# A two-layer graph network kernel: VectorE loads its ring offsets without a bounds check at run time

## The chip, the cores and the metric

The kernel runs on one NeuronCore of a Trainium2 chip. The metric is the device time of one launch in microseconds. Three runs of the kernel before took 1104.64 to 1106.66 us, with a median of 1106.3 us. The profile is of one more execution, whose own time was 1105.7 us and whose span (first to last instruction of the program) was 1103.8 us.

## The reference

There are 6250 nodes with 128 features and 100,000 edges sorted by destination. `h` is the layer norm of `x`, cut at zero. Two layers follow, each with its own weights:

```python
msg = (h[src] + edge_feats) @ Wn.T
agg = segment_sum(msg, dst) / maximum(deg, 1)
x = agg + where(iso, h @ Wi.T, h @ Ws.T)   # iso: nodes without an edge
h = where(x >= 0, x, SLOPE * x)
```

The output is the input `x` plus the second layer's `h`. The sum over the edge features is the same in both layers, so the kernel computes it once, in layer 0.

## The kernel before, in words

The edges are cut into groups of 1536, and each group into 12 chunks of 128. The sum over `h[src]` is made in two ways.

For the first groups (34 in layer 0, 43 in layer 1, the "dense" ones) the kernel builds a matrix of counts: how many edges run from each source node to each destination node. A block of 256 destinations then gets its sum as a product of `h`, split into three bfloat16 parts, with the counts (`product`, L1563). The counts are built chunk by chunk, 516 chunks in all. For each batch of four chunks (`HB = 4`) VectorE makes one-hot tables in four steps (`hots`: L1181, twice L1186, L1191). TensorE multiplies the two tables of one chunk into a 128x238 tile in one of two banks (`chunk`, L1495). VectorE adds this tile into a ring of packed integer counters in `space` (`add_counts`, L1213). Where in the ring it is added depends on the chunk's first destination, so the column offset is data: `c_off` holds the offsets, and `load_offsets` (L1196 to L1200) reads the four offsets of a batch into four registers of VectorE's sequencer. `add_counts` uses one as `ds(off, CW)`. ScalarE unpacks finished counts into bfloat16 pieces (L945).

The other groups (32 in layer 0, 23 in layer 1) are "gathered": GpSimd fetches rows of `h` with indirect DMAs (L830), twelve to a full group, into three buffers. TensorE sums the gathered rows and, in layer 0, the edge features of every group by destination (`event_sums`, L1508), ScalarE copies the sums out (L928), TensorE places them in their window (`event_place`, L1530 to L1533) and VectorE adds them to a block's accumulator (L1243, L1246). An event's one-hot tables are made by VectorE too (L1226, L1233). A finished block is multiplied by the weights (L1570 to L1576), with ScalarE (L962, L968) and VectorE (L1289 to L1313) behind it.

All engines walk the same list of ticks, which a planner writes at build time with an assumed cost for each piece of work. One tick holds one chunk while counts are built. The order of each engine's instructions is therefore fixed, and only semaphores tie the engines together. Around the changed lines the order on VectorE is: in each tick first `add_counts` of the chunk before, then event, block and fold work that falls into the tick, and last one of the four steps of `hots` for the next batch. After the fourth step comes `load_offsets` for that batch, and then the `add_counts` of the next tick. TensorE's `chunk(c)` waits for its batch's tables (`k_hot`, set by L1191) and for the counts of chunk c-2 to be added (`k_add`, set by L1213), since the two banks alternate. `add_counts` waits for its matmul (`k_cnt`).

A few more waits are named below. A gathered event's buffer is refilled only after TensorE has summed the event three before it. Layer 1's gathers start once all rows of layer 0 are stored.

Of the kernel before, what the change touches and what calls it, by code (L numbers as in the profile page):

```python
# [6 lines left out]
def gnn_program(nc, x, src, dst, edge_attr, Wn0, Ws0, Wi0, Wn1, Ws1, Wi1, out):  # L7
# [52 lines left out]
    RING = RING_U * UNIT_C  # L60
    HB = 4
# [58 lines left out]
    def chunk_of(i):  # L120
        return CHUNKS * GROUP_ORDER[i // CHUNKS] + i % CHUNKS
# [209 lines left out]
    with ctx:  # L331
        def sb(name, shape, dt=fp32):
            return ctx.enter_context(nc.sbuf_tensor(name, shape, dt))
# [60 lines left out]
        c_off = sb("c_off", [1, CHUNKS * GROUPS], i32)  # L394
# [621 lines left out]
        def _(dve):  # L1016
# [180 lines left out]
            def load_offsets(batch):  # L1197
                c = chunk_of(HB * batch)
                offsets[batch] = nc.values_load_multi_w_load_instructions(
                    c_off[0:1, c:c + HB], engines=[mybir.EngineType.DVE], min_val=0, max_val=RING - 1)[1]  # L1200

            def add_counts(i):

# [114 lines left out]
            with dve.If(mixed_dve == 0):  # L1318
                for layer in range(2):
                    plan = plans[layer]  # L1320
                    batch0 = plan.c0 // HB
                    if not layer:
                        for step in range(4):
                            hots(batch0, step)
                        load_offsets(batch0)
                        dve.wait_ge(s_h0, 16 * STEPS)
                    for t in range(plan.ticks):
# [31 lines left out]
                        if HB * batch < CHUNK0[2] and 0 <= at < plan.n_chunks:  # L1359
                            hots(batch, at % HB)  # L1360
                            if at % HB == HB - 1:
                                load_offsets(batch)
# [308 lines left out]
```

## Time and profile before

| what | value |
|---|---|
| median of 3 runs | 1106.3 us |
| profiled execution, its own time | 1105.7 us |
| its span | 1103.8 us |
| TensorE busy | 921.4 us, 83% |
| VectorE busy | 664.3 us, 60% |
| GpSimd busy | 652.9 us, 59% |
| ScalarE busy | 533.2 us, 48% |
| counting of chunks (L1213) runs | from about 61 to 794 us |

Busy time counts an engine's own instructions. What an engine's sequencer does alone (register operations, assertions, loads into registers, waits on semaphores) is not in it, but a source line's view shows such instructions under the engine's name with a "q" behind it: DVEq is VectorE's sequencer. PE is TensorE's matmul, PEld its load of weights, DVE is VectorE, ACT ScalarE, POOL GpSimd. The idle time before an instruction is given in brackets with what ended it. Where that is "issue", the engine waited for nothing that the profile shows.

### The profile page before, as it was taken

Reading aid. Unit: us, or ns where it says so; the run is one execution under the profiler, and the core shown is the slowest. Engines: PE = TensorE matmul, PEld = TensorE weight load, DVE = VectorE, ACT = ScalarE, POOL = GpSimd, SP = SyncE. Lnnn points to the kernel's source line nnn. Section 1 sums busy time; section 2 is a strip of 40 time slices with the busy share of each in tenths; the row PEclk is TensorE's granted clock in tenths of the full one; section 3 lists DMA queues with packets and bytes.
Section 4 is the critical chain, followed back from the end, with each engine's and each line's share of the span. In section 5 each row is a group of like instructions: output and inputs, shape, how many; then the busy total and the mean of one; then the engine's idle time right before and its main releaser. Section 6 shows DMA issues by size and latency. Waiting matters only on the chain. (4 is left out here: it accounts for less than half of the span.)

```text
span 1103.8 us, 25717 instructions
## 1 busy us (share of the span) xinstructions
PE 921.4 (83%) x8790; PEld 703.1 (64%) x8790; DVE 664.3 (60%) x2150; ACT 533.2 (48%) x535; POOL 652.9 (59%) x652
## 2 busy tenths in 40 slices
PE   2136889898798988979989897297999999999994
PEld 1113657576565665747757575275788888888883
DVE  5988777776867767878777777567522222222214
ACT  6811524444243442445451641862476767666641
POOL 2077777776767566757665000777777777576600
PEclk9985899899898999989989898699999999999998
DMA  5354867877677676788685430422266768576511
GB/s 162 117 160 134 246 190 211 232 222 195 185 207 221 166 229 179 219 233 233 197 229 144 141 101 21 119 61 81 63 172 191 228 183 239 150 229 185 164 48 34
DMA packets 230518, 185.39 MB, mean 168 GB/s; under 512 B 18994, under 2 KB 206962, under 8 KB 230388
## 3 DMA queue, kind: packets, MB, share of 16 engines
q1 hardware_dynamic: 206702, 138.54, 42.9%
q0 software_dynamic: 20480, 41.98, 14.5%
q10 hardware_dynamic: 3206, 3.20, 1.0%
q8 instruction: 74, 1.21, 0.5%
q14 instruction: 56, 0.46, 0.1%
HBM read 143.88 MB, written 39.77 MB: 166 GB/s over the span
## 5 line engine op out<-in xcount | busy, mean ns | idle before, releaser
L830 POOL DMA_INDIRECT rows_space<-h_rows,idx x640 | 645.4, 1008 | 400.2 <-issue 187.1
L1563 PE MATMUL p_all<-x_space,space 128*128 128x256 bf16 x4500 | 578.8, 278 | 22.1 <-ACT x_space L945 13.3
L1563 PEld LDWEIGHTS p_all<-x_space,space 128*128 128x128 bf16 x4500 | 451.0, 101 | 116.0 <-issue 17.6
L945 ACT ACTIVATE x_space<-space 128x2176 bf16<-128x2176 uint8 x180 | 349.7, 1976 | 45.0 <-PE p_all L1563 26.6
L1213 DVE TENSOR_TENSOR space<-space,p_all 128x238 f32 x516 | 203.8, 395 | 158.0 <-PE p_all L1495 121.7
L1495 PE MATMUL p_all<-hot_space 128*128 128x238 bf16 x516 | 191.9, 375 | 107.8 <-DVE space L1213 57.4
L928 ACT ACTIVATE u_sb<-p_all 128x257 f32<-128x257 f32 (+2 forms) x89 | 28.2, 317 | 282.2 <-PE p_all L1508 264.4
L1495 PEld LDWEIGHTS p_all<-hot_space 128*128 128x128 bf16 x516 | 58.5, 114 | 161.2 <-issue 90.5
L1508 PE MATMUL p_all<-rows_space,hot_space 128*32 128x129 f32 (+1 forms) x2844 | 116.0, 299 | 0.9 <-issue 0.2
L1289 DVE SCALAR_TENSOR_TENSOR y<-p_all,met,mean 128x128 f32<-128x128 f32 x100 | 30.3, 344 | 138.3 <-ACT mean L968 138.3
L1508 PEld LDWEIGHTS p_all<-rows_space,hot_space 128*32 128x32 f32 x2844 | 79.2, 118 | 33.4 <-issue 31.9
L1186 DVE TENSOR_TENSOR hot_space<-iota_code,code_tab 128x476 bf16<-128x476 bf16 x258 | 100.4, 389 | 0.0
L1243 DVE TENSOR_TENSOR acc<-acc,p_all 128x160 f32<-128x160 f32 (+6 forms) x132 | 38.2, 296 | 80.7 <-PE p_all L1533 80.7
L962 ACT ACTIVATE hT<-p_all 128x256 f32<-128x256 f32 x50 | 19.1, 381 | 109.4 <-PE p_all L1570 100.2
L968 ACT ACTIVATE mean<-p_all,rdeg 128x128 f32<-128x128 f32 x100 | 31.0, 361 | 82.1 <-PE p_all L1576 72.4
L1576 PE MATMUL p_all<-wsT,hT 128*128 128x256 f32 x200 | 65.2, 411 | 0.0
L956 ACT ACTIVATE space<-space 128x2176 int32<-128x2176 int32 x29 | 57.0, 2012 | 0.5
L1181 DVE TENSOR_TENSOR hot_space<-iota_lane,lane_tab 128x512 bf16<-128x512 bf16 x129 | 53.1, 412 | 2.2 <-issue 2.2
L1191 DVE TENSOR_TENSOR hot_space<-hot_space,val_tab 128x512 bf16<-128x512 bf16 x129 | 53.0, 410 | 0.0
L1226 DVE TENSOR_TENSOR hot_space<-iota,rel 128x384 f32<-128x384 f32 x89 | 48.5, 545 | 0.0
L1575 PE MATMUL p_all<-wnT,agg 128*128 128x128 f32 x200 | 44.0, 304 | 1.9 <-ACT hT L962 1.9
L1575 PEld LDWEIGHTS p_all<-wnT,agg 128*128 128x128 f32 x200 | 34.5, 210 | 6.4 <-ACT hT L962 2.8
(143 smaller groups left out, 542.8 us busy)
## 6 DMA issues: line engine op xcount, KB each, us to landing
rows_space<-in_edge_attr SPq DMA_DIRECT2D x260, 192.0 KB
count_units<-space SPq DMA_DIRECT2D x24, 1088.0 KB
space<-count_units SPq DMA_DIRECT2D x24, 1088.0 KB, 8.7
rows_space<-h_rows,idx POOLq DMA_INDIRECT x640
h_in<-h_rows SPq DMA_DIRECT2D x50, 128.0 KB
e_in<-e_sums SPq DMA_DIRECT2D x50, 128.0 KB
h_rows<-x_space SPq DMA_DIRECT2D x5, 640.0 KB, 3.3
e_sums<-acc SPq DMA_DIRECT2D x25, 128.0 KB, 1.7
```

What stands on the lines that cost most here:

```text
L830: pool.indirect_dma_start(out=to[:, q, :], out_offset=None, in_=h_dram[layer][:, :], in_offset=bass.IndirectOffsetOnAxis(ap=idx[:, s, q:q ...
L945: act.activation(piece_sb[:, n % PIECES, 0:g, half * UNIT_C:(half + 1) * UNIT_C], packed_u8[:, 0:g, at:at + UNIT_C, r], ACT.Copy).then_inc ...
L956: act.activation(packed[:, :, at:at + UNIT_C], packed[:, :, at:at + UNIT_C], ACT.Copy, scale=0.0).then_inc(k_clear, 1)
L1181: dve.tensor_tensor(lane_hot[i][:, :, :], iota_lane[:, :, :], lane_tab[:, c:c + HB].unsqueeze(1).broadcast_to([P, P, HB]), ALU.is_equal).t ...
L1186: dve.tensor_tensor(code_hot[i][:, at, :], iota_code[:, at, :], code_tab[:, c:c + HB].unsqueeze(1).broadcast_to([P, CODES // 2, HB]), ALU. ...
L1191: dve.tensor_tensor(lane_hot[i][:, :, :], lane_hot[i][:, :, :], val_tab[:, c:c + HB].unsqueeze(1).broadcast_to([P, P, HB]), ALU.mult).then ...
L1213: dve.tensor_tensor(into, into, p_cnt[i % 2].rearrange("p (g w) -> p g w", w=CW), ALU.add).then_inc(k_add, 1)
L1495: nc.tensor.matmul(p_cnt[c % 2], lane_hot[i][:, :, k], code_hot[i][:, :, k], start=True, stop=True).then_inc(k_cnt, 1)
L1508: ins = nc.tensor.matmul(p_u[U * j:U * j + U, at:at + width], unit_hot[i][:, k, j, :], table[:, SLOTS * j + k, :], start=(k == 0), stop=(k ...
L1563: ins = nc.tensor.matmul(p_prod[mg % 2], h_parts[:, part, GT * r + g, :], piece_sb[:, n % PIECES, g, :], start=(r == 0 and i == 0), stop=( ...
L1575: nc.tensor.matmul(p_blk[j][:, 0:D], pairs[:, :, j], wnT[:, layer, :], start=True, stop=True)
L1576: ins = nc.tensor.matmul(p_blk[j][:, D:3 * D], hT[:, j, :], wsT[:, layer, :], start=True, stop=True)
```

## The change

```diff
@@ -1197,7 +1197,8 @@
             def load_offsets(batch):
                 c = chunk_of(HB * batch)
                 offsets[batch] = nc.values_load_multi_w_load_instructions(
-                    c_off[0:1, c:c + HB], engines=[mybir.EngineType.DVE], min_val=0, max_val=RING - 1)[1]
+                    c_off[0:1, c:c + HB], engines=[mybir.EngineType.DVE], min_val=0, max_val=RING - 1,
+                    skip_runtime_bounds_check_because="c_off is a first destination modulo RING")[1]
```

## Rows read from the trace of the kernel before

**Rows 1.** The page, its second part: busy tenths in 40 slices, TensorE's clock

```profile
PE   2136889898798988979989897297999999999994
DVE  5988777776867767878777777567522222222214
PEclk9985899899898999989989898699999999999998
```

**Rows 2.** Busy time by stretch: engine busy us (instructions), granted clock, DMA share, GB/s

```profile
core 0: us, PE busy (x) PEld busy (x) DVE busy (x) ACT busy (x) POOL busy (x), PEclk, DMA share, GB/s
0.00:120.00 120.00, 47.24 (x340) 27.37 (x340) 97.23 (x316) 55.62 (x87) 56.65 (x53) 0.83 0.53 153
120.00:605.00 485.00, 431.60 (x4423) 310.25 (x4425) 361.35 (x1227) 198.49 (x200) 335.13 (x333) 0.94 0.73 207
605.00:697.00 92.00, 74.38 (x603) 53.70 (x591) 68.58 (x219) 39.48 (x39) 3.72 (x4) 0.89 0.28 85
697.00:794.00 97.00, 75.57 (x645) 58.82 (x646) 60.36 (x156) 52.55 (x40) 74.75 (x74) 0.88 0.29 80
794.00:1050.00 256.00, 253.30 (x2456) 221.20 (x2455) 61.45 (x187) 173.39 (x148) 180.75 (x188) 1.00 0.67 191
```

**Rows 3.** Waits, 0 to 120 us: engine, line, what ended them; sum, times, longest

```profile
PE p_all L1495 <- DVE hot_space L1191: 22.2, 7, 14.7
PE p_all L1495 <- DVE space L1213: 15.7, 16, 1.7
```

**Rows 4.** Waits, 120 to 605 us

```profile
POOL rows_space L830 <- issue: 96.6, 317, 0.3
DVE space L1213 <- PE p_all L1495: 75.4, 91, 2.1
POOL rows_space L830 <- PE p_all L1508: 50.6, 16, 6.6
...
PE p_all L1495 <- DVE space L1213: 29.5, 34, 3.6
...
DVE space L1213 <- issue: 23.1, 31, 1.7
PE p_all L1495 <- DVE hot_space L1191: 20.4, 22, 2.2
```

**Rows 5.** TensorE's waits, 605 to 697 us

```profile
PE p_all L1495 <- DVE space L1213: 6.2, 12, 1.1
PE p_all L1495 <- DVE hot_space L1191: 3.3, 3, 1.7
```

**Rows 6.** TensorE's waits, 697 to 794 us

```profile
PE p_all L1495 <- DVE space L1213: 6.0, 6, 1.8
PE p_all L1495 <- DVE hot_space L1191: 3.1, 3, 1.3
```

**Rows 7.** Source line L1199: ns min/median/max, first and last start us

```profile
L1199 DVEq FUSED_REGOPS  x516: 183/183/190, 59.8 to 789.2; - x172
L1199 DVEq SEQ_ASSERT  x516: 23/23/23, 60.0 to 789.4; - x172
L1199 DVEq TENSOR_LOAD <-c_off x129: 339/343/1217, 59.4 to 788.0; - x129
```

**Rows 8.** Source line L1213: the same columns

```profile
L1213 DVEq FUSED_REGOPS  x516: 57/64/71, 61.0 to 793.8; - x172
```

**Rows 9.** VectorE in order of time, three batches: start us, us, instruction, idle before

```profile
75.59 0.41 DVE L1191 TENSOR_TENSOR hot_space<-hot_space,val_tab 128x512 bf16<-128x512 bf16 x1
75.93 0.38 DVE L1213 TENSOR_TENSOR space<-space,p_all 128x238 f32 x1
...
302.59 0.41 DVE L1191 TENSOR_TENSOR hot_space<-hot_space,val_tab 128x512 bf16<-128x512 bf16 x1
304.31 0.40 DVE L1213 TENSOR_TENSOR space<-space,p_all 128x238 f32 x1 [1.31 <-issue]
...
788.27 0.42 DVE L1191 TENSOR_TENSOR hot_space<-hot_space,val_tab 128x512 bf16<-128x512 bf16 x1
789.80 0.40 DVE L1213 TENSOR_TENSOR space<-space,p_all 128x238 f32 x1 [1.11 <-PE p_all L1495]
```

**Rows 10.** TensorE in order of time around the second of these batches

```profile
301.81 0.39 PE L1495 MATMUL p_all<-hot_space 128*128 128x238 bf16 x1
```

**Rows 11.** GpSimd's waits, 60 to 270 us

```profile
POOL rows_space L830 <- issue: 47.2, 155, 0.3
```

## The prediction

> **What bounds the kernel now.** I read the page's slices first [rows 1]. The reader is to see two parts. Up to about 790 us TensorE and VectorE are both busy at seven to nine tenths and neither is full; after it VectorE falls to two tenths and TensorE stays at nine. The busy times by stretch say it in numbers [rows 2]: from 794 to 1050 us TensorE works 253.3 of 256 us, so there it is the bound and nothing on VectorE can give time. From 120 to 605 us it works 431.6 of 485 us, VectorE 361.35 and GpSimd 335.1. No engine fills the stretch by busy time alone.
>
> The waits say who holds whom. TensorE's idle time in these 485 us is 53.4 us, and 29.5 + 20.4 = 49.9 us of it is the chunk matmul L1495 waiting for VectorE [rows 4]. VectorE's own idle time is 123.6 us, of which 75.4 + 23.1 us stand in front of L1213 [rows 4]. An engine that makes another wait and is itself 25% idle has a cost that busy time does not count. The view of the changed source line shows it [rows 7]: behind each of the 129 loads VectorE's sequencer runs four pairs of a register operation (183 ns) and an assertion (23 ns). In the timeline, L1191 ends at 303.00 us and L1213 starts at 304.31 [rows 9], although the matmul that L1213 needs, begun at 301.81, ended at 302.20 [rows 10]. So the 1.31 us of idle time are the sequencer's. The last batch shows 1.11 us of the same kind [rows 9]; there the profile names L1495 as what ended the wait, but the row's label alone proves nothing, as the sequencer was at its assertions until 789.4 us in either case [rows 7].
>
> **The change, part by part.** Removed are the 516 assertions and, as I take it, the 516 register operations of L1199 that work out what is asserted. These take 183 ns where the address computation of L1213, a register operation too, takes 64 [rows 7, 8], which fits two comparisons and their conjunction. The loads stay (343 ns median), and so does the address computation.
>
> Time of one batch's checks: the last load starts at 788.0 us and takes about 0.34, and the last assertion starts at 789.4 and takes 0.02 [rows 7], so about 1.1 us, of which 4 x (183 + 23) = 0.82 us is in instructions and the rest between them. For 129 batches that is 142 us of sequencer time. Not all is bare: at 75.59 us L1191 is followed by L1213 with no idle time [rows 9], since VectorE still had longer instructions queued. Over the whole timeline 122 of the 129 batches have idle time right behind L1191, 107.5 us in sum (one from the middle and the last of these are in [rows 9]): 5.2 us before 120, 72.8 from 120 to 605, 16.1 from 605 to 697, 13.4 from 697 to 794. That is what VectorE can win in time of its own. Where it stops being late, the next thing that is late is the matmul. Holding every matmul where it is now, I find about 25 us of the 107.5 in which L1213 would still wait for L1495, so 82 us is VectorE's gain if TensorE does not move.
>
> The other end is TensorE, which sets the time as soon as VectorE is early. It can win only what it now waits for VectorE at L1495. By stretch: 22.2 + 15.7 us before 120, less the one wait of 14.7 us which is the start of counting, leaves 23.2 [rows 3]; then 49.9 [rows 4], 9.5 [rows 5] and 9.1 [rows 6].
>
> The sum takes the smaller of the two in each stretch and a share of it, because part of these waits have other causes (event adds, block work and the splitting of `h` make VectorE late too) and because new small waits appear where two engines with a fixed order and two banks between them come to equal speed. Before 120: 5.2, of which 4. From 120 to 605: 49.9, of which I take four fifths, 40. From 605 to 697: 9.5 x 0.8 = 7.5. From 697 to 794: 9.1 x 0.6 = 5.5, less because there the products wait for ScalarE and for the parts of `h` as well. After 794: nothing is lost and nothing won, as TensorE is full and what comes before it only shifts. Sum 57 us. Against the profiled execution, 1105.7 - 57 = 1048.7; its time is 0.6 us under the median of the runs, so against the median 1049.3. I say 1049.
>
> Ends of the range of this case: no less than half of the TensorE waits, (5.2 + 49.9 + 9.5 + 9.1) / 2 = 37, so 1069; no more than VectorE's 82 us, so 1024. The upper gain exceeds the 73.7 us of TensorE's visible waits. I keep it, since matmuls' ends are modelled and a short stall can hide in a busy figure, and since the granted clock is 0.94 from 120 to 605 and 1.00 where TensorE never waits [rows 2]: fewer waits may give clock back.
>
> One rule speaks against the change; as a mechanism of this kernel it is the third rival below. It stands in the Trainium skill. In Perfetto Trace Analysis, section "DVE / Act Engine Instruction", the sequencer pushes an instruction into a queue and goes on to decode the next while the engine works. By that, 1.1 us of sequencer work would be hidden behind the queued work of VectorE, and the change would be worth nothing; the trace agrees at 75.59 us only, and disagrees in 122 of 129 batches.
>
> **The rivals.**
> *The arithmetic stays.* Only the assertions go. Each pair takes 1.1 / 4 = 0.278 us, of which 0.183 is the register operation; an assertion with the two gaps around it costs about 0.06, so 0.24 a batch, a fifth of the check. Gain 57 x 0.24 / 1.1 = 12, with bounds 8 and 20: about 1094. For it: I infer from durations alone what the register operation does. Against it: 183 against 64 ns [rows 7, 8].
> *Others take over early.* From 60 to 270 us GpSimd issues gathers without a wait for anyone [rows 11], so there it sets its own pace of (335.1 + 96.6) / 333 = 1.30 us each [rows 2, 4], 15.6 us a group, while the planner puts 13 ticks between gathered events; at 5.5 us for four ticks, which is 87 batches in 485 us, 13 ticks take 18 us. With 1 us less a batch they would take 15, less than GpSimd needs. If TensorE then waits for rows up to 270 us, some 12 us of the 40 are lost there and, with the waits on VectorE that stay, half of the rest of the sum: gain about 25 to 35, time 1076. Against it: from 270 us on GpSimd itself waits 50.6 us for buffers [rows 4], so it runs up to three groups ahead.
> *It is hidden anyway.* The sequencer's work lies beside VectorE's queued work, as at 75.59 us, and the idle time in front of L1213 comes from elsewhere and stays. Then nothing is won: within 2 us of 1106. Against it: idle time of 1.31 and 1.11 us behind L1191, with the assertions in it [rows 7, 9], and 49.9 of TensorE's 53.4 idle us are chunk waits [rows 4].
> *Slower.* Faster chunks run into missing gathered rows, and TensorE's many short waits become fewer and long ones, at which its granted clock falls as it stands at 0.89 and 0.88 in the two stretches with solid waits [rows 2]. At clock 0.94 the stretch from 120 to 605 holds 431.6 x 0.94 = 406 us of work at full clock. At 0.80 this takes 507 us, 75 more, against 57 won: 1124. It decides from where the clock passes below 406 / (431.6 + 57) = 0.83. The slices of before show such a level only where TensorE is at three to seven tenths [rows 1].
>
> **How the numbers follow.** The likeliest case has a chance of 0.72, the early takeover 0.14, the arithmetic that stays 0.07, hidden 0.03, slower 0.04. About 0.2% (2 us) is what a measurement of this kernel can tell from no change. Faster is the sum of the first three, 0.93; same 0.03; slower 0.04. The range from 1026 to 1082 holds most of the likeliest case, from near its end to 1069, and the takeover, and leaves out 0.14 for the last three and a little at the low end.
>
> **What would show it.** In the profile after, L1199 has 129 loads and neither of the other two forms; if 516 register operations remain, the first rival is true. The idle time behind L1191 falls from 107.5 to about 25 us. TensorE's waits at L1495 for VectorE fall from 49.9 to 10 or so from 120 to 605 us, and its busy share there rises from 0.89 to 0.96 or more; a takeover by GpSimd would show as waits of L1508 on gathered rows and no idle time of L830 but "issue". From 794 us on, the stretch keeps its length. The prediction is wrong if idle time of VectorE merely moves from L1213 to other lines, or if the granted clock falls under 0.9 in the long stretch.

## The result, and the profile after

The kernel after takes 1088.66 us (median of 4 runs, 1085.64 to 1090.87) against 1105.47 us of the kernel before (4 runs). The ratio is 0.9848, with a 95% interval from 0.9814 to 0.9882. It is faster by 17 us, where 57 were forecast and a range of 1026 to 1082 us was given. The profiled execution took 1086.75 us, its span is 1084.8 us.

The changed line first. Its view in the kernel after has one row where [rows 7] have three:

```profile
L1199 DVEq TENSOR_LOAD <-c_off x129: 337/344/1100, 59.9 to 769.1; - x129
```

Register operations and assertions are both gone, 1032 instructions. The loads now run from 59.9 to 769.1 us, before from 59.4 to 788.0. So all that was won (19 us of span in the profiled executions) was won while chunks are counted. What follows the last load takes 315.8 us in both, as forecast. Within the counting, the 115th load, about where layer 0's chunks end, starts at 673.4 us after and 689.5 before, as I read from the two timelines: 16 us come from layer 0 and 3 from layer 1.

Busy time by stretch of the kernel after, with the stretches moved so that they hold about the same work as those of [rows 2]:

```profile
0.00:120.00 120.00, 48.55 (x355) 28.36 (x356) 99.12 (x322) 57.54 (x88) 57.05 (x51) 0.91 0.55 157
120.00:589.00 469.00, 424.11 (x4387) 308.14 (x4385) 359.37 (x1219) 195.83 (x199) 344.65 (x336) 0.95 0.76 213
589.00:681.00 92.00, 74.38 (x616) 54.61 (x613) 70.48 (x224) 40.18 (x40) 4.09 (x3) 0.89 0.28 85
681.00:775.00 94.00, 76.38 (x645) 59.26 (x646) 60.54 (x156) 51.85 (x39) 72.05 (x73) 0.87 0.29 81
775.00:1031.00 256.00, 253.30 (x2456) 221.11 (x2454) 61.85 (x187) 173.42 (x148) 181.49 (x190) 1.00 0.68 191
```

The long stretch became shorter by 16 us, from 485 to 469. TensorE is busy 90% of it (89% before) and VectorE 77% (75%). The granted clock is 0.95 where it was 0.94. So both engines still have idle time there, TensorE 45 us and VectorE 110.

The waits from 0 to 120 us, and then from 120 to 605 us, where [rows 3] and [rows 4] had those of before:

```profile
PE p_all L1496 <- DVE hot_space L1191: 22.2, 7, 14.8
PE p_all L1496 <- DVE space L1214: 13.9, 14, 1.7
```

```profile
DVE space L1214 <- PE p_all L1496: 76.7, 107, 2.3
POOL rows_space L830 <- PE p_all L1509: 23.4, 11, 6.6
PE p_all L1496 <- DVE hot_space L1191: 24.5, 21, 2.9
PE p_all L1496 <- DVE space L1214: 19.0, 15, 4.9
DVE space L1214 <- issue: 1.3, 3, 0.7
```

All lines behind the change have moved down by one: L1496 is the chunk matmul, L1214 the addition of its counts. VectorE's idle time put down to "issue" fell from 23.1 to 1.3 us, but what it waits for TensorE did not fall (75.4 and 76.7 us). TensorE's waits for added counts fell from 29.5 to 19.0; its waits for tables (L1191) did not fall, they are 24.5 us against 20.4. These 485 us hold some 16 us more of the work than before; from 120 to 589 us the four waits between the engines are 74.8 (VectorE for TensorE), 23.4 (GpSimd), 22.8 (tables) and 19.0 (added counts), which says the same.

To see where the idle time went I sorted the idle time in front of each addition by the chunk's place in its batch, from the timelines, for chunks 24 to 455 (95 to 691 us before, 93 to 675 after). Place 3 is the addition that stands right behind L1191 and the load.

| chunks 24 to 455, us | before | after |
|---|---|---|
| time they take | 596.5 | 581.8 |
| VectorE idle ahead of additions, places 0, 1, 2, 3 | 8.8, 8.0, 17.6, 92.3 | 34.1, 16.4, 24.3, 25.7 |
| VectorE idle elsewhere | 23.6 | 33.4 |
| TensorE idle ahead of chunk matmuls, places 0, 1, 2, 3 | 27.5, 9.6, 17.0, 15.3 | 29.9, 0.1, 14.6, 16.7 |

At place 3 VectorE lost 66.6 us of idle time. At the other places and elsewhere it gained 50.1 us (6.8 of them in waits for two DMA results, of `e_sums` and `e_in`). The rest, 16.5, is about what the stage became shorter (14.7). TensorE lost much idle time at one place only: place 1, 9.6 us to 0.1. Its busy time in the same chunks (columns as in [rows 2]), before and then after:

```profile
94.78:691.25 596.47, 522.24 (x5148) 373.00 (x5147) 446.16 (x1504) 240.98 (x242) 354.88 (x351) 0.92 0.66 189
92.78:674.55 581.77, 516.81 (x5148) 373.22 (x5147) 447.93 (x1505) 240.24 (x242) 366.38 (x354) 0.93 0.68 194
```

One batch of the kernel before shows the wait at place 1, and beside it one of the kind that stayed. VectorE's two rows come first, then TensorE's:

```profile
572.41 0.41 DVE L1191 TENSOR_TENSOR hot_space<-hot_space,val_tab 128x512 bf16<-128x512 bf16 x1
574.33 0.40 DVE L1213 TENSOR_TENSOR space<-space,p_all 128x238 f32 x1 [1.50 <-issue]
572.89 0.38 PE L1495 MATMUL p_all<-hot_space 128*128 128x238 bf16 x1 [1.95 <-DVE hot_space L1191]
...
574.88 0.37 PE L1495 MATMUL p_all<-hot_space 128*128 128x238 bf16 x1 [1.17 <-DVE space L1213]
```

The tables are ready at 572.82 and the matmul of place 0 starts at once; its wait of 1.95 us was over before this batch's checks could matter. The checks then hold up the addition until 574.33, and the matmul of place 1 waits 1.17 us for it.

A few microseconds of the kernel after show how the remaining idle time comes about. VectorE in order of time:

```profile
550.75 0.41 DVE L1214 TENSOR_TENSOR space<-space,p_all 128x238 f32 x1 [0.41 <-PE p_all L1496]
...
552.30 0.41 DVE L1214 TENSOR_TENSOR space<-space,p_all 128x238 f32 x1 [0.39 <-PE p_all L1496]
552.62 0.48 DVE L1244 TENSOR_TENSOR acc<-acc,p_all 128x320 f32<-128x320 f32 x1
553.02 0.30 DVE L1247 TENSOR_TENSOR acc_d<-acc_d,p_all 1x160 f32<-1x160 f32 x1
553.25 0.41 DVE L1191 TENSOR_TENSOR hot_space<-hot_space,val_tab 128x512 bf16<-128x512 bf16 x1
```

TensorE in the same microseconds:

```profile
550.23 0.37 PE L1496 MATMUL p_all<-hot_space 128*128 128x238 bf16 x1
550.42 0.62 PE L1564 MATMUL p_all<-x_space,space 128*128 128x256 bf16 x4
550.88 0.44 PE L1531 MATMUL p_all<-place,u_sb 128*128 128x160 f32 x2
551.25 0.23 PE L1532 MATMUL p_all<-place,u_sb 128*1 128x160 bf16 x1
551.41 0.54 PE L1534 MATMUL p_all<-place,u_sb 128*128 128x160 f32 x2
551.78 0.37 PE L1496 MATMUL p_all<-hot_space 128*128 128x238 bf16 x1
...
553.71 0.39 PE L1496 MATMUL p_all<-hot_space 128*128 128x238 bf16 x1 [1.13 <-DVE hot_space L1191]
```

The matmul at 551.78 stands in the written order behind four product matmuls and the placing of an event, so VectorE waits 0.39 us for it. Then VectorE makes the last table step at 553.25, and TensorE, which had nothing else in its order, waits 1.13 us for that. First one engine waits for the other, then the other way round. TensorE's wait at 553.71 is put down to VectorE, and no check is anywhere near it: VectorE was late by its waits for TensorE and by the additions of the tick. The Trainium skill ("TensorE: Matmul & The Clock Gate", section "Step-by-step: what each phase is for") says that TensorE's queue can pull a load of weights ahead, while matmuls keep their program order. The rows agree: the matmul of 551.78 follows the event's matmuls, which it does not need.

### The profile page after: what moved, and what is told of

Its sections match the earlier page's. It is cut to its first block and busy times, and to the rows that moved or that the text cites. A ratio compares the mean times of both kernels' runs of the same rounds, so it can differ in the third digit from the quotient of the medians.

```text
span 1084.8 us, 24685 instructions
## 1 busy us (share of the span) xinstructions
PE 916.0 (84%) x8790; PEld 703.2 (65%) x8790; DVE 666.7 (61%) x2150; ACT 532.5 (49%) x535; POOL 661.2 (61%) x652
## 5 line engine op out<-in xcount | busy, mean ns | idle before, releaser
L830 POOL DMA_INDIRECT rows_space<-h_rows,idx x640 | 653.7, 1021 | 372.9 <-issue 188.3
L1214 DVE TENSOR_TENSOR space<-space,p_all 128x238 f32 x516 | 204.1, 396 | 127.3 <-PE p_all L1496 117.3
L1496 PE MATMUL p_all<-hot_space 128*128 128x238 bf16 x516 | 192.0, 376 | 95.4 <-DVE hot_space L1191 51.4
L1496 PEld LDWEIGHTS p_all<-hot_space 128*128 128x128 bf16 x516 | 58.6, 114 | 142.4 <-issue 71.3
L968 ACT ACTIVATE mean<-p_all,rdeg 128x128 f32<-128x128 f32 x100 | 31.1, 362 | 83.5 <-PE p_all L1577 71.2
L1181 DVE TENSOR_TENSOR hot_space<-iota_lane,lane_tab 128x512 bf16<-128x512 bf16 x129 | 52.9, 410 | 1.6 <-issue 1.6
L1191 DVE TENSOR_TENSOR hot_space<-hot_space,val_tab 128x512 bf16<-128x512 bf16 x129 | 53.3, 413 | 0.0
L1576 PE MATMUL p_all<-wnT,agg 128*128 128x128 f32 x200 | 43.5, 301 | 1.9 <-ACT hT L962 1.9
```

The lines of the kernel that those rows point to most:

```text
L830: pool.indirect_dma_start(out=to[:, q, :], out_offset=None, in_=h_dram[layer][:, :], in_offset=bass.IndirectOffsetOnAxis(ap=idx[:, s, q:q ...
L1181: dve.tensor_tensor(lane_hot[i][:, :, :], iota_lane[:, :, :], lane_tab[:, c:c + HB].unsqueeze(1).broadcast_to([P, P, HB]), ALU.is_equal).t ...
L1191: dve.tensor_tensor(lane_hot[i][:, :, :], lane_hot[i][:, :, :], val_tab[:, c:c + HB].unsqueeze(1).broadcast_to([P, P, HB]), ALU.mult).then ...
L1214: dve.tensor_tensor(into, into, p_cnt[i % 2].rearrange("p (g w) -> p g w", w=CW), ALU.add).then_inc(k_add, 1)
L1496: nc.tensor.matmul(p_cnt[c % 2], lane_hot[i][:, :, k], code_hot[i][:, :, k], start=True, stop=True).then_inc(k_cnt, 1)
L1576: nc.tensor.matmul(p_blk[j][:, 0:D], pairs[:, :, j], wnT[:, layer, :], start=True, stop=True)
```

## The experiments

Three theories were named. Theory P (place): a delay on VectorE costs by what stands behind it and by how much work of TensorE lies beside it. Theory A (amount): a fixed, small share of any time of VectorE is paid. Theory G: GpSimd's gathers take over once the checks are gone. Times below are medians; the kernel before took 1105.32, 1105.95 and 1104.36 us in the three sets of runs. Intervals are of the ratio to the kernel before.

**e1 and e2: the load, without and with its checks, moved behind L1181.** One edit, made in the kernel after (e1) and in the kernel before (e2):

```diff
-                            if at % HB == HB - 1:
+                            if at % HB == 0:
                                 load_offsets(batch)
```

> The kernel after, with the load of the offsets moved three ticks forward: behind L1181, the first of the four table steps, not behind L1191, the last. It is the control for the next run. Both theories: the load alone (0.34 us a batch) is hidden, so within 4 us of the kernel after (1088.7).

> The kernel before, its checks kept, with the load and its checks moved behind L1181. Theory P (place): before, the checks stood behind L1191, when TensorE already had the tables it waits for, so only the add of chunk 4k-1 was late, and TensorE worked meanwhile. Behind L1181 the same 1.1 us delay L1191 as well, and TensorE waits for it: the checks then cost 25 to 50 us against e1, a time of 1115 to 1140. Theory A (amount): the 107 us of idle time cost 17 because VectorE has spare time in most batches, wherever they stand: 15 to 20 us against e1, a time of 1104 to 1109. Theory G (GpSimd's gathers take over up to 300 us): the same as A.

Measured: e1 1088.6 us (0.9816 to 0.9864), e2 1112.56 us (1.0044 to 1.0086). e1 came out as all named it. The same checks cost 24 us here and 17 at their old place, so place matters, but 24 is just under the 25 that P named as its least, and e2's time just under its 1115; A and G (20 at most) are further off. P's reason missed too: it named TensorE's waits for tables, and these are 48.8 us in e1 and 51.1 in e2. The better evidence is where TensorE waits. At the old place the checks stand ahead of the addition of chunk 4k-1, and the wait they add is TensorE's at place 1, the matmul that reuses that chunk's tile (0.1 to 9.6 us). Here they stand ahead of the addition of chunk 4k, and the wait they add is at place 2: by the same count over chunks 24 to 455, TensorE's idle time at places 0, 1, 2, 3 is 27.4, 0.1, 16.8, 17.2 in e1 and 30.0, 0.1, 27.5, 15.9 in e2. The wait moved by one chunk with the checks. The row for added counts among TensorE's waits over the whole span, first in e1 and then in e2:

```profile
PE p_all L1496 <- DVE space L1214: 45.8, 41, 4.6
```

```profile
PE p_all L1495 <- DVE space L1213: 60.1, 55, 2.8
```

**e3: load and checks twice, at the place of before.**

```diff
                             if at % HB == HB - 1:
                                 load_offsets(batch)
+                                load_offsets(batch)
```

> The kernel before, with each batch's offsets loaded and checked twice, one behind the other, at the place of before: 1.1 us of checks and 0.34 us of load more a batch, 186 us of sequencer time in sum. Theory P: the first 1.1 us lay beside work of TensorE that was free to run, a second one finds that cover used up and stands mostly bare, so it costs 70 to 150 us, far more than the 17 of the first. Theory A: in proportion, 17 to 25 us. Theory G: up to 300 us little, behind it as P, so 40 to 90 us.

Measured: 1249.01 us (1.1277 to 1.1329). The first dose costs 17 us, the second 144. P's range held it; A and G are out. The view of the source line and TensorE's waits in e3:

```profile
L1199 DVEq FUSED_REGOPS  x1028: 183/183/190, 59.5 to 932.8; - x172
L1199 DVEq SEQ_ASSERT  x1028: 23/23/23, 59.7 to 933.1; - x172
L1199 DVEq TENSOR_LOAD <-c_off x257: 337/342/1148, 59.0 to 931.6; - x129
```

```profile
PE p_all L1496 <- DVE space L1213: 165.1, 151, 3.4
PE p_all L1496 <- DVE hot_space L1191: 49.0, 37, 14.7
```

TensorE's waits for added counts are 165.1 us in this kernel, 57.4 in the kernel before and 42.5 in the kernel after. Its waits for tables are 49.0, 48.9 and 51.4. The checks act through the first row alone.

```diff
+                for k in range(4):
+                    nc.s_assert_within(offsets[batch][k % HB], 0, RING - 1)
```

> The kernel after, with four lighter checks behind each unchecked load: one register operation (a single comparison) and one assertion for each offset. If a light check takes 0.15 to 0.25 us, this is 0.6 to 1.0 us a batch, less than the 1.1 of before. Theory P (part of the sequencer's time is covered by TensorE's work and the cost rises steeply only above the amount of before): 3 to 10 us over the kernel after, 1092 to 1099. Theory A (in proportion to the time behind the load): 9 to 15 us, 1098 to 1104.

> As e5, but each offset checked twice, eight light checks a batch and no second load: 1.2 to 2.0 us a batch. Theory P: the part above 1.1 us stands almost bare, 0.1 to 0.9 us times 129, less some, on top of the 17: 1110 to 1190. Theory A: in proportion, 18 to 31 us over the kernel after, 1107 to 1120.

Measured: e5 1092.2 us (0.9853 to 0.9893), e6 1099.12 us (0.9912 to 0.9952). e5 lies at the low end of P's range and below A's; e6 lies below both, so it decides nothing between them. The doses came out smaller than named: a light check is an ALU operation of 43 ns and an assertion of 23, and e6 has 516 ALU operations and 1032 assertions, not 1032 of each. The median time from the end of the load to the last assertion is 0.53 us a batch in e5 and 0.75 in e6. With the kernels of one place only, the table is this (idle times for chunks 24 to 455):

| kernel | checks, us a batch | time, us | chunks 24 to 455 | VectorE idle, place 3 | TensorE idle, place 1 |
|---|---|---|---|---|---|
| after | 0 | 1088.7 | 581.8 | 25.7 | 0.1 |
| e5 | 0.53 | 1092.2 | 587.5 | 44.3 | 1.6 |
| e6 | 0.75 | 1099.1 | 590.2 | 60.9 | 4.7 |
| before | 1.11 | 1105.5 | 596.5 | 92.3 | 9.6 |
| e3 | 2.59 (with a load) | 1249.0 | 719.2 | 251.6 | 105.4 |

Over 129 batches the first 1.11 us are 143 us of VectorE's sequencer and cost 17, an eighth. The next 1.48 us are 191 and cost 144, three quarters. The last column climbs in the same way: slowly at first, then almost in step. Single differences between the first four rows (3.5, 6.9, 6.4 us) are near what the runs scatter by, so no finer curve is read from them.

**e7 and e8: less work for TensorE, with and without the checks.** The third part of `h` is left out of the products:

```diff
                     g, part = i // 3, i % 3
+                    if part == 2 and i < size - 1:
+                        continue
```

> The kernel before without the third of the three parts of h in the products (all but the last of these matmuls are left out, so the output is less exact): 1500 of 4500 matmuls of 109 ns go, 60 us of TensorE's work while chunks are counted and 70 after it. The order of everything else stays. Theory P: with less of TensorE's work in the ticks VectorE is the bound and little covers the checks, so the counting gives back only 5 to 20 of the 60 us: 1015 to 1035 with the 70 of the end. Theory A: most of the 60 come back in both kernels of this pair, 975 to 995 here.

> The kernel after with the same matmuls left out. The difference to e7 is what the checks cost where TensorE has less to do. Theory P: 45 to 80 us, since the cover is gone. Theory A: 15 to 20 us, as in the full kernels. Theory G (gathers): 15 to 30 us, as the gathers' pace then holds both kernels in the first 300 us.

Measured: e7 1042.8 us (0.9408 to 0.9469), e8 1012.41 us (0.9125 to 0.9167). The checks cost 30 us in this pair and 17 in the full kernels. So TensorE's products do cover part of them, but P's 45 to 80 was too much, and e7 lies above both windows named for it. A's 20 at most is out, and 30 is the upper end of what G named, so G has to be judged by where the waits are. The counts for chunks 24 to 455 say the same without the end of the kernel: 611 product matmuls fewer take 17.4 us off with the checks (596.5 to 579.1) and 32.0 without them (581.8 to 549.8). At 109 ns each (the median from one start to the next) they are 67 us of TensorE's time; a quarter of it comes back while the checks are there, half when they are gone. So the checks cost 29.3 us in these chunks. TensorE's idle time at place 1 is 16.7 us in e7 and 0.1 in e8. The rest is mostly in its busy time, which is 10 us longer in e7 for the same instructions at the same granted clock (first e7, then e8):

```profile
95.16:674.31 579.15, 470.94 (x4537) 312.54 (x4536) 444.34 (x1504) 241.09 (x242) 361.14 (x351) 0.90 0.69 194
92.67:642.52 549.85, 460.84 (x4537) 314.93 (x4536) 443.25 (x1505) 240.25 (x242) 370.65 (x354) 0.90 0.72 205
```

GpSimd's gathers did enter, but in layer 1, and with the checks too (22.6 us in e7). This row of e8 is for the whole span:

```profile
PE p_all L1509 <- DMA rows_space<-h_rows,idx: 26.9, 12, 4.9
```

Up to 740 us only one of these 12 waits falls, of 0.5 us, and the full kernels, before and after, have no such row. So theory G, as a reason of the 40 us that failed to come, is out. Gathers were nearer than before, though: from the end of a group's gathers to TensorE's first use of them there were 12 to 13 us for the first five groups before, and 6 to 10 after.

**e4 and e9: tables one batch further ahead, without and with the checks.** A third set of tables lies in the space of `lo_all`, which nothing needs by then:

```diff
+        third = lo_all[:, :, :].rearrange("p q s -> p (q s)")
+        lane_hot.append(third[:, 0:LANE_W]...)
+        code_hot.append(third[:, LANE_W:LANE_W + CODE_W]...)
...
-                c, i = chunk_of(HB * batch), batch % 2
+                c, i = chunk_of(HB * batch), batch % 3
...
-                    at_least(dve, k_cnt, HB * (batch - 1))
+                    at_least(dve, k_cnt, HB * (batch - 2))
...
-                            hots(batch, at % HB)
+                            if HB * (batch + 1) < CHUNK0[2]:
+                                hots(batch + 1, at % HB)
```

> The kernel after, with a third set of one-hot tables (in the space of lo_all, which is free by then) and the tables made one batch further ahead, so that TensorE never waits for L1191. Theory P, in its wider form (each engine waits for the other because neither may run ahead by more than a tick or two): TensorE's 29.9 us of waits for tables go, and half or more of them are time, 1060 to 1075. Theory A: VectorE's idle time is spare time and does not set the pace, so within 5 us of 1089. Theory G: nothing is won before 300 us; 5 to 12 us after it.

> e4 with the checks of before. The difference to e4 is what the checks cost when TensorE has its tables a batch ahead. Theory P: the reuse of the two count tiles (the add of chunk 4k-1, on which the matmul of chunk 4k+1 waits) carries the cost, and it is there still; with more lead TensorE is nearer to the next limit, so 17 to 30 us, 1097 to 1110. If the tables' wait (L1191) had carried the cost of the checks, it would now be gone: 0 to 8 us, 1080 to 1088.

Measured: e4 1079.95 us (0.9747 to 0.9798), e9 1104.7 us (0.9981 to 1.0006). e4 is the fastest kernel that computes everything, 9 us under the kernel after. P had said 15 to 30 less and A at most 5, so both missed. The 9 us lie in G's window (5 to 12), but G wanted them after 300 us for want of gathered rows, and the kernel after has no wait for rows in any stretch. TensorE's waits in e4 show why it was less:

```profile
PE p_all L1501 <- DVE space L1217: 74.3, 79, 5.0
PE p_all L1501 <- DVE hot_space L1194: 14.8, 1, 14.8
```

The waits for tables are gone but for the start, 51.4 us down to 14.8. Those for added counts grew from 42.5 to 74.3. TensorE reached the next limit, the two count tiles. With the checks (e9) the third set of tables is worth nothing, and the checks cost 25 us. P had named 17 to 30. So the tables' wait was not what carried them. The reuse of the tiles was, as P said: by the count over chunks 24 to 455, TensorE's idle time at place 1 is 25.6 us in e9 and 9.2 in e4, 16.4 of the 24.4 us by which these chunks differ.

**e10, e12 and e11: other work of VectorE shortened.** In e10 (from the kernel after) and e12 (from the kernel before) only 16 of the 128 lanes are scaled:

```diff
-                    dve.tensor_tensor(lane_hot[i][:, :, :], lane_hot[i][:, :, :],
+                    dve.tensor_tensor(lane_hot[i][:, 0:16, :], lane_hot[i][:, 0:16, :],
```

> The kernel after with L1191 cut to an eighth of its table (16 of 128 lanes are scaled, so most counts are not weighted by their field). That takes some 0.25 us a batch, 32 us in sum, from VectorE just in front of the signal on which TensorE waits for its tables. Theory P (place): VectorE's time in front of that signal is worth more than time behind it: half or more comes back, 15 to 30 us, 1059 to 1074. Theory A (a share of 17 in 142 or of 17 in 107, wherever): 4 to 6 us, 1083 to 1085.

> e10 with the checks of before. The difference to e10 is what the checks cost when VectorE has 0.25 us a batch less to do elsewhere. If what matters is how far VectorE as a whole lags behind TensorE, they cost less than 17: 8 to 14 us. If they cost by the one wait behind them alone, 15 to 20 us as before.

In e11 (from the kernel after) the degree sums are not added:

```diff
-                    if kind != 'H':
-                        into = acc_d[:, slot, c0:c1]
-                        ins = dve.tensor_tensor(into, into, p_d[:, off:off + c1 - c0], ALU.add)
```

> The kernel after without the additions of degree sums (L1247, 98 instructions of 247 ns, 24 us; the degrees stay zero). They sit in the ticks in which a gathered or edge event is added, where VectorE and TensorE both have most to do. Theory P: these ticks are full on both engines, and a third to three quarters come back: 8 to 18 us, 1071 to 1081. Theory A: 3 to 4 us, 1085.

Measured: e10 1079.9 us (0.9744 to 0.978), e12 1102.37 us (0.9962 to 0.9995), e11 1081.1 us (0.9768 to 0.9802). L1191 takes 180 ns in e10 where it took 413, 30 us less over 129 batches, and 9 came back; e11 removed 24 us and gave back 8. So without the checks about a third of VectorE's engine time is paid, at both places. That is more than A said for either. It is less than P's 15 to 30 for the place ahead of the tables' signal, and just under the 8 that P named as its least for the degree sums. With the checks the same shortening of L1191 is worth 2 to 3 us, and the checks cost 22 us on top of e10. Both named results for e12 (8 to 14, 15 to 20) missed. The count explains it: VectorE's idle time at place 3 grew from 92.3 us before to 118.4 in e12, by about what L1191 lost. Load and checks ran beside L1191 in any case, so a shorter L1191 only made the bare part of them longer.

## Why the prediction was wrong

Point by point, by its own steps:

- **What is removed** held: both kinds of instruction went, the loads stayed, and the rival in which the arithmetic stays is out. Its time (1094) and its bounds (a gain of 8 to 20) fit what was measured by luck alone.
- **VectorE's side** held as far as it was a reading. The idle time right behind L1191 fell from 107.5 to 31.1 us (about 25 were forecast). (Seven batches of the 129, not only the one at 75.59 us, had none there before.) But I called 82 us "VectorE's gain if TensorE does not move". That number holds each wait against a matmul at its old time, one wait by itself. In sum it is false: the next addition came earlier too, and waited for its own matmul. Of 66.6 us, 50.1 came back as idle time of VectorE at other places.
- **TensorE's side is the step that failed.** I took all its waits for VectorE at L1495 (49.9, 9.5 and 9.1 us from 120 us on; ahead of that VectorE's 5.2 bounded the sum, not the 23.2) as time that the checks made, and three to four fifths of them as won. The row names the engine that was waited for, not what had made that engine late. The checks stand behind L1191. They cannot delay the tables of their own batch, so the L1191 waits had no direct part in them, and they stayed (48.9 us before, 51.4 after). From 120 to 605 us both kinds together fell from 49.9 to 43.5 us where 10 were forecast, and TensorE's busy share rose from 0.89 to 0.90 where 0.96 were. Of the additions the checks delay one in four, and only the matmul two chunks later waits for it: over chunks 24 to 455 these waits were 9.6 of 69.4 us. That term, measured by itself, is the visible part of the gain. TensorE's busy time gave another 5.4 us (522.2 to 516.8), and with all idle time (9.3 less) that makes the 14.7 us of these chunks. The busy part can be short stalls that busy time hides, as e7 and e8 show them at one clock, or the granted clock, 0.92 before and 0.93 after; for this pair the two are not told apart. Where I wrote 4, 40 and 7.5 us up to the end of layer 0's counting, 16 were measured, and where I wrote 5.5 for layer 1, 3.
- **After 794 us** no change was forecast and none was measured: the last load stands 315.8 us ahead of the end in both.
- **The upper end** rested on the hope that the clock comes back with fewer waits. It went from 0.94 to 0.95 in the long stretch, where most waits stayed. The rival in which the clock falls is out too. The 73.7 us called TensorE's visible waits took VectorE's 5.2 for the first stretch; with TensorE's own 23.2 they are 91.7. And the slices clearly below a clock of 0.83 [rows 1] have TensorE at six and at two tenths, not at three to seven.
- **The takeover** rival named the wrong engine in its mechanism and too large a gain (25 to 35). No gathered row was waited for. What took over was the written work of TensorE and VectorE themselves: without the checks half of the TensorE work taken away comes back as time (e8; with them a quarter, e7), and a third of the VectorE work (e10, e11).
- **The range** was drawn from half of one sum (37 us) to all of the other (82), and widened to a gain of 24 for the takeover. Both were sums over a whole engine's waits, so both had the same flaw, and the measured 17 us lie under all three.

Shown by the runs: the cost is far from proportional (e3, e5, e6), it depends on place and moves TensorE's wait with it (e1, e2), TensorE's work covers part of it (e7, e8), and the tables' waits do not carry it (e9). The wait at place 1 is the largest part that can be seen, but not the whole: 9.5 of 14.7 us between before and after, 16.4 of 24.4 between e9 and e4, 16.6 of 29.3 between e7 and e8. Argued and not shown: that in the kernel after most of the remaining waits are of the mutual kind seen at 550 us. e4 took one of the two ties away and won 9 us. More count tiles, which would take the other, were not tried.

## What to carry to other kernels

Where two engines wait for each other in a fixed order, neither's idle time is a gain that waits to be taken. Before pricing a removed delay, name the one instruction that the delay holds up, then the first instruction of the other engine that waits for that one, and start from those waits alone; here they were 9.6 of the 14.7 us won in the same chunks, where the rows for the engine pair held several times as much. And doubling a suspected cost does not tell what removing it is worth: this one cost 144 us when doubled and gave 17 when removed.

## What the runs showed of the hardware

A checked offset took 0.28 us of VectorE's sequencer (183 ns of register operation, 23 ns of assertion, the rest between them), a check with one comparison 0.13 us (43 and 23 ns), and the load of four offsets 0.34 us at the median whether checks follow or not. None of this is in the engine's busy time, 664.3 us before and 666.7 after. The Trainium skill ("Perfetto Trace Analysis", section "DVE / Act Engine Instruction") lets the sequencer go on to the next instruction once one is handed to the engine. The trace agrees, as the load of the kernel before starts 0.69 us (median of 129) ahead of L1191, the instruction written before it. But that lead is short. The load and its checks take 1.45 us, and the last assertion ends behind L1191's end in 111 of the 129 batches, so in most batches the checks are hidden only in part, as in the row of [rows 9] with 1.31 us of idle time. Of the 143 us of checks, 17 were paid.
